# Low-rank and channel-mixing residual on eight cores: A's rows gathered by indirect DMA, the first pair loaded in halves, sums split around the low-rank product

### What does this kernel compute?

```python
def reference(x, itok_B_3_7, itok_B_0_15, L0_cond_A, L0_cond_B, L1_cond_weights):
    # x (128, 64, 1024), A (8, 1024, 16), B (8, 16, 1024), weights (16, 64, 64), all float32
    B_sel = L0_cond_B[itok_B_3_7]
    A_sel = L0_cond_A[itok_B_3_7]
    Bx = jnp.einsum('bni,bri->bnr', x, B_sel)
    x = x + jnp.einsum('bnr,bor->bno', Bx, A_sel)      # SCALING is 1
    W = L1_cond_weights[itok_B_0_15]
    return x + jnp.einsum('bct,bcd->bdt', x, W)
```

### What was edited?

A's rows are gathered for each quad by one indirect DMA, issued by GpSimd, with row numbers that VectorE works out from a broadcast load of the ids; the table of A in SBUF and GpSimd's copies are gone. The gathers of quads 1 to 3 wait until x's pair 2q has landed. W's table lies on partitions 32 to 95 and is picked in pieces of 32 partitions. The first pair of x is loaded in two halves, four idle products stand between its transposes and its `mix`, the picks of W are reordered, and the sums of the next pair are split in two around the low-rank product.

```diff
-IDLE = 31
+IDLE = (31, 4)
...
-    PART = BANK // 2
-    a_home = [(quadrant[0], slice(0, PART)), (quadrant[2], slice(PART, BANK))]
+    w_home = slice(ROWS, ROWS + C)
...
-            load(0)
-            sp.dma_start(w_table[:], w_rows).then_inc(w_loaded, 16)
+            for h in range(H):
+                cols = slice(h * BANK, (h + 1) * BANK)
+                sp.dma_start(x_pair[:, 0, cols], x[0:PAIR, :, cols].rearrange("b c t -> (b c) t")
+                             ).then_inc(x_first[h], 16)
+            sp.dma_start(w_table[w_home], w_rows).then_inc(w_loaded, 16)
             sp.dma_start(b_table[:], b_cols).then_inc(b_loaded, 16)
             load(1)
-            for home, cols in a_home:
-                sp.dma_start(a_table[home], a_rows[:, :, :, cols].rearrange("r h a t -> (r h) a t")
-                             ).then_inc(a_loaded, 16)
...
-            pool.wait_ge(ids_ready, 2)
-            adapter_of = loaded_ids(pool, 0, adapters)
-
-            pool.wait_ge(a_loaded, 16 * len(a_home))
+            nc.gpsimd.iota(place_raw[:], [[0, 1]], base=0, channel_multiplier=adapters).then_inc(place_counted, 1)
+            pool.wait_ge(a_rows_known, QUAD)
             for q in range(quads):
-                for j in range(QUAD):
-                    for home, cols in a_home:
-                        last = nc.gpsimd.tensor_copy(
-                            a_sel[quadrant[j], q, cols].rearrange("k (n t) -> k n t", n=1),
-                            a_table[home, bass.ds(adapter_of[QUAD * q + j], 1), :])
-                last.then_inc(a_picked, 1)
+                if q >= 1:
+                    pool.wait_ge(x_loaded[PAIR * q], 16)
+                nc.gpsimd.indirect_dma_start(
+                    a_sel[:, q, :], None, a_rows.rearrange("r h a t -> (r h a) t"),
+                    bass.IndirectOffsetOnAxis(ap=a_row_of[:, q:q + 1], axis=0)).then_inc(a_fetched[q], 16)
...
+            act.dma_start(spread_raw[:], ids_rows[:, 0, :].to_broadcast([P, batches])).then_inc(spread_loaded, 16)
...
                 for b in range(PAIR):
-                    last = nc.vector.tensor_tensor(
-                        w_mix[rows_of[b], p, :].rearrange("q (n d) -> q n d", n=1),
-                        w_table[:, bass.ds(mix_of[PAIR * p + b], 1), :],
-                        identity[0:C, 0:C].rearrange("q (n d) -> q n d", n=1), ALU.add)
+                    for part in range(C // ROWS):
+                        last = nc.vector.tensor_tensor(
+                            w_mix[quadrant[PAIR * b + part], p, :].rearrange("q (n d) -> q n d", n=1),
+                            w_table[quadrant[1 + part], bass.ds(mix_of[PAIR * p + b], 1), :],
+                            identity[quadrant[1 + part], w_home].rearrange("q (n d) -> q n d", n=1), ALU.add)
                 last.then_inc(w_picked, 1)
+
+            def find_a_rows():
+
+                dve.wait_ge(place_counted, 1)
+                nc.vector.tensor_copy(place[:], place_raw[:]).then_inc(place_ready, 1)
+                dve.wait_ge(spread_loaded, 16)
+                nc.vector.tensor_scalar(spread[:], spread_raw[:], 0, adapters - 1, ALU.max, ALU.min
+                                        ).then_inc(spread_ready, 1)
+                dve.wait_ge(place_ready, 1)
+                dve.wait_ge(spread_ready, 1)
+                for j in range(QUAD):
+                    nc.vector.tensor_scalar(a_row_of[quadrant[j]],
+                                            spread[quadrant[j]].rearrange("q (n j) -> q j n", j=QUAD)[:, j, :],
+                                            place[quadrant[j]], -j * ROWS * adapters, ALU.add, ALU.add
+                                            ).then_inc(a_rows_known, 1)
...
-            copy_xt(0)
+            find_a_rows()
             dve.wait_ge(w_loaded, 16)
             pick_w(0)
+            copy_xt(0)
             pick_w(1)
+            pick_w(2)
             copy_xt(1)
-            pick_w(2)
             pick_w(3)
             copy_bxt(0)
             copy_bx(0)
             copy_xt(2)
             dve.wait_ge(parity_ready, 1)
             copy_v(0)
+            pick_w(4)
             copy_y(0, 1)
...
                 if q + 1 < quads:
-                    pick_w(PAIR * (q + 1))
-                    pick_w(PAIR * (q + 1) + 1)
+                    pick_w(PAIR * q + 3)
+                if q + 2 < quads:
+                    pick_w(PAIR * q + 4)
                 copy_y(q, 1)
...
-                pe.wait_ge(a_picked, q + 1)
+                pe.wait_ge(a_fetched[q], 16)
...
             turn_x(0, 0)
             turn_x(0, 1)
+            keep_clock(IDLE[1])
             mix(0)
...
             turn_x(3, 0)
-            sum_bx(2)
             add_low_rank(0)
             turn_x(3, 1)
+            sum_bx(2)
             sum_bx(3)
...
                 if q + 1 < quads:
-                    sum_bx(PAIR * (q + 1))
+                    sum_bx(PAIR * (q + 1), range(KH))
                 add_low_rank(q)
                 if q + 1 < quads:
+                    sum_bx(PAIR * (q + 1), range(KH, K))
                     sum_bx(PAIR * (q + 1) + 1)
```

More of the change, by code:

```diff
@@ L61, in cond_resid_kernel @@
         ids = sb("ids", [1, 2, batches], I32)
-        a_table = sb("a_table", [P, adapters, PART])
+        spread_raw = sb("spread_raw", [P, batches], I32)
+        spread = sb("spread", [P, batches], I32)
+        place_raw = sb("place_raw", [P, 1], I32)
+        place = sb("place", [P, 1])
+        a_row_of = sb("a_row_of", [P, quads], I32)
         b_table = sb("b_table", [P, adapters, K, R])
-        w_table = sb("w_table", [C, mixes, C])
+        w_table = sb("w_table", [P, mixes, C])
         idle_rows = sb("idle_rows", [P, P], mybir.dt.bfloat16)
@@ L92, in cond_resid_kernel @@
         idle_ready = sem("idle_ready")
-        a_loaded, b_loaded, w_loaded = sem("a_loaded"), sem("b_loaded"), sem("w_loaded")
+        b_loaded, w_loaded = sem("b_loaded"), sem("w_loaded")
+        spread_loaded, spread_ready = sem("spread_loaded"), sem("spread_ready")
+        place_counted, place_ready = sem("place_counted"), sem("place_ready")
+        a_rows_known = sem("a_rows_known")
+        a_fetched = [sem(f"a_fetched{q}") for q in range(quads)]
+        x_first = [sem(f"x_first{h}") for h in range(H)]
         x_loaded = [sem(f"x_loaded{p}") for p in range(pairs)]
         xt_loaded = [sem(f"xt_loaded{p}") for p in range(turned_pairs, pairs)]
-        a_picked, b_picked, w_picked = sem("a_picked"), sem("b_picked"), sem("w_picked")
+        b_picked, w_picked = sem("b_picked"), sem("w_picked")
         xt_turned = [sem(f"xt_turned{h}") for h in range(H)]
@@ L300, in turn_x @@
             def turn_x(p, h):
-                pe.wait_ge(x_loaded[p], 16)
+                pe.wait_ge(x_loaded[p] if p else x_first[h], 16)
                 if p >= 1:
@@ L309, in turn_x, with sum_bx @@
                 last.then_inc(xt_turned[h], 1)
[L311 to L318, removed]
+            def sum_bx(p, chunks=range(K)):
+                if chunks[0] == 0:
+                    if p >= turned_pairs:
+                        pe.wait_ge(xt_loaded[p - turned_pairs], 16)
+                    pe.wait_ge(b_picked, p + 1)
+                    if p % PAIR == 0 and p >= PAIR:
+                        pe.wait_ge(bxt_copied, p // PAIR)
+                for k in chunks:
                     if p < turned_pairs and k % KH == 0:
@@ L325, in sum_bx @@
                                             chunk, start=(k < GROUPS), stop=(k >= K - GROUPS), tile_position=(0, g * BR))
-                last.then_inc(bx_summed, 1)
+                if chunks[-1] == K - 1:
+                    last.then_inc(bx_summed, 1)
             def fold_bx(q):
@@ L351, in mix @@
                 q, i = divmod(p, PAIR)
-                pe.wait_ge(x_loaded[p], 16)
+                if p == 0:
+                    for h in range(H):
+                        pe.wait_ge(x_first[h], 16)
+                else:
+                    pe.wait_ge(x_loaded[p], 16)
                 pe.wait_ge(w_picked, p + 1)
@@ L371, in add_low_rank, with keep_clock @@
                 last.then_inc(out_summed, 1)
+            def keep_clock(times):
+                for _ in range(times):
+                    nc.tensor.matmul(ps_bx[:, 0, :], idle_rows[:], idle_rows[:], start=True, stop=True)
             pe.wait_ge(idle_ready, 1)
-            for _ in range(IDLE):
-                nc.tensor.matmul(ps_bx[:, 0, :], idle_rows[:], idle_rows[:], start=True, stop=True)
+            keep_clock(IDLE[0])
             pe.wait_ge(identity_ready, 1)
```

### What did one profiled run look like?

How to read it: one execution, slowest core, us unless ns; L and a number is a source line. 1 busy time by engine, 2 the same in 40 slices (tenths; PEclk the granted TensorE clock), 3 DMA queues, 4 the chain that set the end, 5 groups by cost and what they waited for, 6 DMA issues and landing times.

```text
span 46.0 us, 1034 instructions; the slowest of 8 cores (43.8 to 46.0 us)
## 1 busy us (share of the span) xinstructions
PE 31.2 (68%) x367; PEld 16.3 (35%) x367; DVE 17.0 (37%) x44; ACT 11.5 (25%) x30; POOL 13.8 (30%) x40
## 2 busy tenths in 40 slices
PE   1998039359999959995599994999969964000000
PEld 1996039020592647631333632336324220000000
DVE  0600000560006956329522599425592224600000
ACT  0930003540009170637700017000170004400000
POOL 3240000000006989889889883000000000000000
PEclk9999999999999999999999999999999999975555
DMA  0199999899999999699999999999954998269960
GB/s 0 25 264 335 157 196 388 291 192 233 189 264 410 406 410 314 125 214 267 388 392 371 340 395 399 394 322 328 264 192 103 182 290 294 80 144 212 274 257 25
DMA packets 4808, 11.87 MB, mean 258 GB/s; under 512 B 514, under 2 KB 1026, under 8 KB 4802
## 3 DMA queue, kind: packets, MB, share of 16 engines
q1 hardware_dynamic: 3648, 9.70, 72.3%
q10 hardware_dynamic: 1154, 2.10, 14.7%
HBM read 7.60 MB, written 4.19 MB: 256 GB/s over the span
## 4 chain that ended last, share of the span: by engine, by line
PE 52%; DVE 13%; DMA 12%; issue 3%; ACT 2%; DVEq 2%
PE ps_out L359 18%; DMA x_pair<-x 12%; PE ps_out L368 10%; PE ps_xt L307 10%; PE ps_bx L324 7%; DVE y L269 6%; PE ps_sv L336 5%; DVE w_mix L240 4%; ACT y L196 2%; PE ps_sv L345 2%; DVE x_t L249 2%; DVEq L47 1%; DVE bx_t L254 1%; DVEq L240 1%; DVE v L263 1%
## 5 line engine op out<-in xcount | busy, mean ns | idle before, releaser
L170 POOL COPY a_sel<-a_table 32x256 f32 x32 | 12.6, 393 | 12.1 <-DMA a_table<-a_rows 10.7
L359 PE MATMUL ps_out<-x_pair,w_mix 64*64 64x512 f32 x64 | 9.6, 672 | 2.2 <-DVE w_mix L240 1.2
L196 ACT COPY y<-ps_out 128x512 f32<-128x512 f32 x8 | 4.3, 589 | 14.2 <-PE ps_out L368 14.2
L307 PE MATMUL ps_xt<-identity,x_pair 128*128 128x128 f32 x32 | 6.0, 334 | 2.1 <-DMA x_pair<-x 2.1
L269 DVE COPY y<-ps_out 128x512 f32<-128x512 f32 x8 | 5.3, 686 | 3.5 <-PE ps_out L368 3.4
L249 DVE COPY x_t<-ps_xt 128x512 f32<-128x512 f32 x4 | 2.8, 688 | 10.4 <-PE ps_xt L307 10.4
L307 PEld LDWEIGHTS ps_xt<-identity,x_pair 128*128 128x128 f32 x32 | 4.6, 175 | 3.8 <-issue 3.7
L191 ACT COPY x_t<-ps_xt 128x512 f32<-128x512 f32 x4 | 2.3, 586 | 11.6 <-PE ps_xt L307 11.6
L240 DVE TENSOR_TENSOR w_mix<-w_table,identity 64x64 f32<-64x64 f32 x16 | 4.8, 298 | 0.2
L368 PE MATMUL ps_out<-a_sel,v 32*64 32x512 f32 x64 | 4.5, 613 | 0.4 <-DVE v L263 0.4
L375 PE MATMUL ps_bx<-idle_rows 128*128 128x128 bf16 x31 | 3.5, 310 | 1.0 <-DVE idle_rows L227 1.0
(11 more groups left out here) (16 smaller groups left out, 8.4 us busy)
## 6 DMA issues: line engine op xcount, KB each, us to landing
x_pair<-x SPq DMA_DIRECT2D x8, 512.0 KB, 12.1
x_t_direct<-x_turned SPq DMA_DIRECT2D x4, 512.0 KB, 17.1
out<-y SPq DMA_DIRECT2D x8, 256.0 KB, 5.3
out<-y ACTq DMA_DIRECT2D x8, 256.0 KB, 5.5
b_table<-b_cols SPq DMA_DIRECT2D x1, 512.0 KB, 6.9
a_table<-a_rows SPq DMA_DIRECT2D x2, 256.0 KB, 9.7
w_table<-w_rows SPq DMA_DIRECT2D x1, 256.0 KB, 6.5
ids_raw<-ids_rows ACTq DMA_DIRECT2D x1, 0.1 KB
```

Source lines behind the costliest of these rows:

```text
L170: last = nc.gpsimd.tensor_copy(a_sel[quadrant[j], q, cols].rearrange("k (n t) -> k n t", n=1), a_table[home, bass.ds(adapter_of[QUAD * q + ...
L196: nc.scalar.copy(y[:, QUAD * q + j, :], ps_out[:, j, :]).then_inc(y_by_act, 1)
L307: last = nc.tensor.transpose(ps_xt[:, h, n * P:(n + 1) * P], x_pair[:, p, k * P:(k + 1) * P], identity[:])
L359: nc.tensor.matmul(ps_out[rows_of[h], PAIR * i + b, :], w_mix[rows_of[b], p, :], x_pair[rows_of[b], p, h * BANK:(h + 1) * BANK], start=Tru ...
```

### What were the times without the change?

| | |
|---|---|
| time, median of 3 runs | 48.5 us (47.78 to 48.53) |
| profiled execution | 47.87 us |
| its span, slowest core | 46.0 us (cores 43.8 to 46.0) |
| TensorE matmul busy | 31.2 us (68%) |
| VectorE, ScalarE, GpSimd busy | 17.0, 11.5, 13.8 us |
| DMA | 11.87 MB, mean 258 GB/s |

### What was predicted before the run?

The prediction took TensorE to bound the kernel to 38.6 us, then the stores' drain. Gains of 0.5 + 0.4 + 0.5 + 0.5 + 0.5 + 0.4 = 2.8 us, less 1.2 for bytes, left 1.6: 46.9 us, range 45.7 to 48.5.

### Did it help?

The edit cost 8.3% of the run time.

The changed kernel takes 51.67 us (median of 4 runs) against 48.14 us (4 runs too), a ratio of 1.083 with a 95% interval of 1.077 to 1.089: 3.5 us slower, where 1.6 us faster was forecast. Medians are over all runs and ratios leave out disturbed ones, so that a ratio can differ from the quotient of its medians (here 1.073). Where too few runs were left for a ratio, medians and ranges stand alone.

The account below looks back on a forecast made before the run.

Parts of the forecast that it names:

- TensorE bounds the kernel: Whole kernel: TensorE sets the time from its first tile to 38.6 us; the last 7 us are the stores' drain.
- The added 0.5 MB: DMA: gathering 1 MB instead of the 0.5 MB table costs 1.3 to 1.7 us, partly in slack; charged 1.2 us.
- The strongest way to the other side: Gathers push W, B and x's loads behind their use; end 0.6 us later, 49.1 us; slower by over 2% 0.11.
- The start: Before mix(0): transposes begin 0.5 us sooner by two halves, and picking W first saves about 0.4 us.
- the slow stretch: TensorE at half pace after its early gaps, mix(0) 1.98 us against 1.08; shorter gap with idle products returns 0.5 us.
- The middle: From 14.17 us: moving one pair's picks gives 0.5 us, taking sum_bx(2) from ahead of the first low-rank product 0.5 more.
- The loop: Later quads: split sums fill the wait for y, 0.2 us per quad, though eight small picks can hold VectorE's y copy.

### Why was the prediction wrong?

The forecast was 46.9 us (45.7 to 48.5), 1.6 us faster; the kernel became 3.5 us slower. The main cause: the gather of A's rows for the last quad may not be issued before x's pair 6 has landed, which is at 27.6 to 31.4 us on the eight cores, and it then takes about 9 us to land. The last low-rank product needs it near 37.3 us. On four cores it comes 2.5 to 3.6 us late, and the time is that of the slowest core: 51.67 us against 48.14. On that core the step from the last quad's first product, mix(6), to its low-rank product took 6.06 us instead of 3.36, and the product itself ran at the lower granted clock after the wait (2.01 us instead of 1.12): 3.6 us together, where the span of the slowest core grew by 3.8. With that one gather issued after pair 4 the kernel took 49.29 us, and after pair 5 49.42 us (ratio 1.021), while the gathers alone put into the kernel before, with all else old, took 51.58 us. With the last quad's rows fetched by plain transfers behind the same gate it took 50.78 us, so it is the late issue into full DMA queues, much more than the indirect form. Even without the late gather the runs scatter (up to 53.91 us after pair 4, 50.73 after pair 5), which is not explained.

Point by point:

- **TensorE bounds the kernel, so shorter work on its path ends it sooner.** Right for the kernel before, and the step that failed for the new one: the forecast took this chain over and put the wait of the last low-rank product for its gather at nothing, without placing the new gathers in time; the wait was up to 3.6 us. The gates had a price in the profile of before: the load that landed last took 21.9 us from its issue, and these are issued up to 9.2 us in, so loads of x's last pairs land near 30 us. Issue at 30 and 7 to 10 us of landing, the times of other transfers in that profile (median 9.7 us for A's table), is 37 to 40, with the need at 35.2 to 37.4.
- **The added 0.5 MB costs 1.2 us.** Charged as a share of DMA time, which is not how the gather hurt: its lateness did. Crowded DMA shows up as another wait, for the load of x turned: 1.4 us on the slowest core of the changed kernel, and 1.7 on one core of the kernel with the last gather issued after pair 5. No run changes the bytes alone, so that they cause it is not shown.
- **The strongest way to the other side.** The gathers pushing the loads behind their use, 49.1 us. The culprit was right and the direction mostly wrong: in the main the loads held back the gather, by its gate, and not the gather the loads (the 1.4 us just named can be of that kind), and the size was 3.5 us and not 0.6.
- **The start brings 0.9 us (0.5 by halves, 0.4 by picking W first) and 0.5 more from a faster clock.** It lost 0.9 on the mean of the eight cores: mix(0), the first pair's x(W + I), starts at 8.89 against 8.03 us. The halves did their part, as the transposes begin at 4.35 us on the mean against 5.06. (The forecast read the slowest core of before, whose 6.55 was the latest of eight.) But mix(0) waits for W, and there the change lost. W's load is issued behind two half loads instead of one whole (1.65 against 1.19 us) and lands at 7.6 us on the mean instead of 7.0; the first pick starts at 7.82 instead of 7.44, and four picks instead of two put 0.5 us more between it and mix(0). VectorE's row numbers, placed first, wait for a broadcast load of 8 KB that takes 5.2 us to land. On five cores the first pick starts as they end, but W had landed there at most 0.5 us earlier; on the other three the pick still waits for W. The timeline of the changed kernel's slowest core:

```profile
6.49 0.17 DVE L260 TENSOR_SCALAR spread<-spread_raw 128x16 int32<-128x16 int32 x1 [1.32 <-DMA spread_raw<-ids_rows]
...
6.78 0.98 DVE L265 TENSOR_SCALAR a_row_of<-spread,place 32x4 int32<-32x4 int32 x4
...
8.26 0.90 DVE L249 TENSOR_TENSOR w_mix<-w_table,identity 32x64 f32<-32x64 f32 x4 [0.50 <-DMA w_table<-w_rows]
...
9.30 1.86 PE L392 MATMUL ps_out<-x_pair,w_mix 64*64 64x512 f32 x8 [2.55 <-DVE w_mix L249]
```

  With A's table back and no row numbers mix(0) starts at 8.31 on the mean. The four idle products end at 6.76 on this core and TensorE then stands for 2.55 us; mix(0) takes 1.86 us against 1.98 on the slowest core of before. Over all eight cores the products of the first two pairs take 2.94 us together against 2.96, so nothing of the slow stretch was given back.
- **The middle brings 1.0 us** (a pair of picks, and the sums of a later pair, moved out of the way). Nearly right: from mix(0) to mix(2), the loop's first product, it takes 13.19 us instead of 13.97, which is 0.8.
- **The loop brings 0.2 us for each quad.** Wrong in sign for the first quad. The mean step from mix(2) to mix(4) is 6.04 us against 5.66, because eight picks of 32 partitions (1.83 us) stand ahead of VectorE's y copy, and mix(4) waits for it. The forecast named this hold and gave it no price. With four picks on 64 partitions instead (0.92 us), and the last gather early, the step is 5.42 us on five cores. From mix(4) to mix(6), where fewer picks stand in the way, six cores of the changed kernel take 5.42 us against 5.51 before. So the split sums bring about 0.1 us a quad, half of what was forecast, and the picks took back more in the first.

The gains that were to pay for the bytes thus came to nothing by mix(6) (33.76 against 33.16 us on the mean), and the late gather came on top.

### What carries over to other kernels?

A transfer that is issued behind a gate has to be placed in time like any other work: landing of the gate, plus the landing time of transfers in that stretch, against the moment of need, on the slowest core and not on the mean. A gate on a load at the end of a long queue opens late (27.6 to 31.4 us here); one that opened at 22.9 to 25.2 us (pair 5 for pair 6) removed the wait for A's rows altogether. A load or an operation that everything waits for is set back by whatever is put ahead of it: W's load went out 0.5 us later and four picks stood where two had, and together they ate more than the halves had won (0.7 us). When an engine gets more small operations, look at what stands behind them in its order, and whose buffers that releases; what they cost also depends on whether GpSimd works beside them.

### What did the runs show of the hardware?

- Gathers of 256 KB took 7.8 to 10.7 us from issue to landing on core 7 of the changed kernel, with DMA 0.97 to 1.02 busy from 6.4 to 40.3 us. The Trainium skill (DMA: Bandwidth & Descriptors, section Anatomy of one DMA, the path from GpSimd) gives 2.0 us plus bytes over 436 GB/s; by it, 256 KB would take an estimated 2.6 us. No gather here ran on idle queues, so no run shows that figure; in these full queues they took three to four times as much.
- An 8 KB broadcast load took 5.2 us to land, issued at 1.3 us beside the large ones. Whether their traffic or its own form made it so slow, no run tells.
- In the changed kernel a wait of 3.1 us ahead of TensorE's last product went with the lower clock (granted 0.50, 2.01 us for the product) on cores 2 and 7, and not on core 6, which had waited 3.6 us and took 1.12 us. The lower clock cost those two cores 0.9 us; what chose them stays open.
- Each of two things about doubled the time of VectorE's picks: GpSimd's copies beside them (0.44 against 0.23 us each), and eight picks of 32 partitions for four of 64. Together they multiply: eight took 0.9 us more than four without the copies (1.83 against 0.92), and 1.8 us more with them (3.50 against 1.66).
